# Transposed rows of maxima through the score banks of PSUM, in an attention kernel with a two-tile ring

**Trace summary.** One profiled execution on the slowest core, in us unless ns is written; L12 is line 12 of the kernel. 1 busy time (PEld: TensorE's weight loads), 2 busy tenths in 40 slices (PEclk: granted clock), 3 DMA queues, 4 the chain that ended last, 5 costly groups with the idle time before them and its releaser, 6 DMA issues.

```text
span 3224.3 us, 86493 instructions
## 1 busy us (share of the span) xinstructions
PE 3046.5 (94%) x37325; PEld 1190.5 (37%) x37325; DVE 2562.1 (79%) x2466; ACT 2384.1 (74%) x4610; POOL 813.9 (25%) x698
## 2 busy tenths in 40 slices
PE   4899999999999999999999999999999999999984
PEld 3122222223444444444444444444444444443431
DVE  7888888887877888877888877888887878887841
ACT  0078888887777777777777777777777777777783
POOL 1212232223233122222212222212222212223123
PEclk7589999999999999999999999999999999999997
DMA  6322222345343545343445453354444344534211
GB/s 177 101 62 63 71 90 69 92 90 116 94 83 93 103 90 112 93 95 85 91 90 112 98 107 78 81 103 99 107 97 83 93 95 89 112 93 82 58 31 35
DMA packets 166009, 291.11 MB, mean 90 GB/s; under 512 B 36727, under 2 KB 67083, under 8 KB 165478
## 3 DMA queue, kind: packets, MB, share of 16 engines
q1 hardware_dynamic: 165628, 285.59, 39.5%
HBM read 193.17 MB, written 92.31 MB: 89 GB/s over the span
## 4 chain that ended last, share of the span: by engine, by line
PE 81%; DVE 11%; ACT 4%; issue 2%; SPq 1%; DMA 1%; POOL 0%; ACTq 0%; POOLq 0%; DVEq 0%
PE acc L879 25%; PE sc L848 25%; PE ring L859 22%; DVE mx L1260 9%; PE sc L811 5%; ACT probs L967 3%; PE sc L808 2%; PE ring L829 2%; PE ring L839 0%; ACT ctx_t L999 0%; SPq L498 0%; DVE xhat L1237 0%; SPq L609 0%; DMA xt<-rest_t 0%; DVE stats L1216 0%
## 5 line engine op out<-in xcount | busy, mean ns | idle before, releaser
L1260 DVE TENSOR_REDUCE mx<-ring 128x1 f32<-128x1024 f32 x2048 | 2425.5, 1219 | 507.4 <-PE ring L859 499.8
L967 ACT ACTIVATE probs<-sc 128x512 f32<-128x512 f32 x4096 | 2155.6, 602 | 573.9 <-PE sc L848 569.1
L859 PE MATMUL ring<-k_aug,q_aug 96*32 96x512 bf16 (+1 forms) x13696 | 1560.1, 382 | 60.3 <-DVE mx L1260 46.5
L848 PE MATMUL sc<-q_aug,k_aug 99*32 99x512 bf16 (+1 forms) x13696 | 1527.4, 381 | 28.2 <-ACT probs L967 19.2
L879 PE MATMUL acc<-probs,v_sb 128*32 128x512 f32 x8192 | 1071.9, 595 | 3.8 <-ACT ctx_t L999 3.7
L848 PEld LDWEIGHTS sc<-q_aug,k_aug 99*32 99x32 bf16 (+1 forms) x13696 | 418.5, 95 | 899.3 <-ACT probs L967 539.7
L859 PEld LDWEIGHTS ring<-k_aug,q_aug 96*32 96x32 bf16 (+1 forms) x13696 | 411.3, 96 | 639.1 <-DVE mx L1260 344.6
L879 PEld LDWEIGHTS acc<-probs,v_sb 128*32 128x32 f32 x8192 | 236.4, 110 | 230.7 <-issue 72.8
L439 POOL CAST msp<-mx 128x32 bf16<-128x32 f32 x64 | 13.5, 211 | 1201.8 <-DVE mx L1260 1201.8
L1042 POOL TENSOR_TENSOR ctx_t<-ctx_t,rden_b 128x2048 f32<-128x2048 f32 x32 | 145.8, 4555 | 673.5 <-DMA rden_b<-rdens 673.5
L985 ACT ACTIVATE q<-sc,w_a 128x512 f32<-128x512 f32 x110 | 75.6, 687 | 45.4 <-PE sc L811 43.9
(11 more groups left out here) (114 smaller groups left out, 930.4 us busy)
## 6 DMA issues: line engine op xcount, KB each, us to landing
k_aug<-parts_k SPq DMA_DIRECT2D x300, 128.0 KB
q_aug<-parts_q SPq DMA_DIRECT2D x300, 128.0 KB
parts_k<-ksp SPq DMA_DIRECT2D x32, 768.0 KB, 4.5
parts_q<-qsp SPq DMA_DIRECT2D x32, 768.0 KB, 3.6
xv<-xt SPq DMA_DIRECT2D x32, 512.0 KB, 5.4
res_sb<-resid SPq DMA_DIRECT2D x32, 512.0 KB, 6.6
rden_b<-rdens SPq DMA_DIRECT2D x256, 64.0 KB, 2.3
xk<-xt SPq DMA_DIRECT2D x31, 512.0 KB, 3.7
```

Source lines behind the costliest of these rows:

```text
L848: last = pe.matmul(bank[m, :], k_aug[rows, g % 2, h, 128 * kc + m.start:128 * kc + m.stop], q_aug[rows, g % 2, h, 512 * qh:512 * qh + 512] ...
L859: last = pe.matmul(region[m, half, :], q_aug[rows, par, h, 128 * qb + m.start:128 * qb + m.stop], k_aug[rows, par, h, 512 * half:512 * hal ...
L967: act.activation(probs[:, n % PRING, score_head(g, j), :], bank, ACT.Exp).then_inc(s["exp_done"], 1)
L1260: dve.tensor_reduce(mx[:, u // 32, u % 32 // 4, h:h + 1], region, AX.XY, ALU.max).then_inc(free, 1)
```

**Old kernel.**

| | us |
|---|---|
| median of 3 executions | 3227.87 (3226.01 to 3229.38) |
| the profiled execution's own time, and its span | 3226.82, 3224.3 |
| TensorE busy (PE) | 3046.5 (94%) |
| VectorE busy (DVE) | 2562.1 (79%) |
| ScalarE busy (ACT) | 2384.1 (74%) |
| GpSimd busy (POOL) | 813.9 (25%) |
| VectorE's maxima, 2048 reductions, mean 1.219 | 2425.5 |
| ScalarE's exponentials, 4096, mean 0.602 | 2155.6 |

**Reference program.**

```python
w = jax.nn.softmax(jnp.einsum('bshd,bzhd->bhsz', q, k) / jnp.sqrt(DV), axis=-1)   # first attention
vw = jnp.einsum('bhsz,bzhd->bshd', w, v).reshape(b, s, NHEADS * DV)
out = vw @ Wo.T + bo
...
for c in range(NUM_NOD):                                                           # the cell
    q = ew[c, 0] * (nodes[in_q] @ We[eq] + be[eq])
    k = ew[c, 1] * (nodes[in_k] @ We[ek] + be[ek])
    v = ew[c, 2] * (nodes[in_v] @ We[ev] + be[ev])
    o = _mha(q, k, v, Wq[c], Wk[c], Wv[c], Wo[c])
    nodes[c] = act_w[c] * o + q
out = _layernorm(nodes[NUM_NOD - 1], ln_g, ln_b)
```

**Change tried.** The `mrow` uses leave the list of the ring and enter that of the score banks, at the head of their slot. TensorE claims a score bank for the eight transposes and signals `scores_ready`; ScalarE copies out of that bank and signals `exp_done`; the DMA queue waits for `exp_done`. Slot, order on TensorE and order on ScalarE stay.

```diff
 def ring_uses(g):
...
-        uses += first_chores(g, n) + tiles[0] + mid_chores(g, n) + tiles[1]
+        uses += tiles[0] + chores(g, n) + tiles[1]
...
+def maximum_rows(g, n):
+
+    return [("mrow", 1)] * (n == AT_MROW1 and has_b(g)) + [("mrow", 0)] * (n == AT_MROW0 and has_max(g))
...
 def sc_uses(g):
...
-        uses += scores[:2] + projections(g, n) + scores[2:]
+        uses += maximum_rows(g, n) + scores[:2] + projections(g, n) + scores[2:]
...
             def mrow_move(g, pair, hg, par, done, before):
 
-                evacuated(sp, g, pair, ("mrow", hg))
+                sc_emptied(sp, g, pair, ("mrow", hg))
...
+            def maximum_row(g, pair, use):
+                kind, hg = use
+                done = value("mrow", g, pair, 1 if hg else 1 + has_b(g))
+                pe.wait_ge(s["m_split"], done)
+                bank = sc_claim(pe, g, pair, use)
+                for k in range(NB):
+                    last = pe.matmul(bank[32 * (k // 2):32 * (k // 2) + 3 * GROUP, 128 * (k % 2):128 * (k % 2) + 128],
+                                     msp[:, hg, k].rearrange("p a h -> p (a h)"), identb[:, :], start=True, stop=True)
+                last.then_inc(s["scores_ready"], 1)
...
-                if kind == "mrow":
-                    done = value("mrow", g, pair, 1 if hg else 1 + has_b(g))
-                    pe.wait_ge(s["m_split"], done)
-                    region = claim(pe, g, pair, use)
-                    for k in range(NB):
-                        last = pe.matmul(region[32 * (k // 2):32 * (k // 2) + 3 * GROUP, 0, 128 * (k % 2):128 * (k % 2) + 128],
-                                         msp[:, hg, k].rearrange("p a h -> p (a h)"), identb[:, :], start=True, stop=True)
-                    last.then_inc(s["ring_full"], 1)
-                elif kind == "out":
+                if kind == "out":
...
-                        for use in (first_chores, mid_chores)[half](g, n):
-                            chore(g, pair, use)
-                        if half:
+                        if half == 0:
+                            for use in maximum_rows(g, n):
+                                maximum_row(g, pair, use)
+                        else:
+                            for use in chores(g, n):
+                                chore(g, pair, use)
                             for use in projections(g, n):
                                 projection(g, pair, use)
...
-                elif use[0] == "mrow":
-                    region, free = filled(act, g, pair, use)
-                    act.activation(mrow_sb[0:96 + 3 * GROUP, use[1], :], region[0:96 + 3 * GROUP, 0, 0:S // 4],
-                                   ACT.Copy).then_inc(free, 1)
+
+            def maximum_row(g, pair, use):
+                bank = sc_filled(act, g, pair, use)
+                act.activation(mrow_sb[0:96 + 3 * GROUP, use[1], :], bank[0:96 + 3 * GROUP, 0:S // 4], ACT.Copy).then_inc(s["exp_done"], 1)
 
             def body(g, pair):
                 for n in range(SLOTS):
-                    for use in first_chores(g, n):
-                        chore(g, pair, use)
+                    for use in maximum_rows(g, n):
+                        maximum_row(g, pair, use)
```

More of the change, by code:

```diff
@@ L144, in chores @@
     out = []
-    if n == AT_MROW1 and has_b(g):
-        out.append(("mrow", 1))
     if n == AT_OUT and has_out(g):
@@ L150, in chores @@
         out.append(("t1", 0))
-    if n == AT_MROW0 and has_max(g):
-        out.append(("mrow", 0))
     if n == AT_T2 and tail(g) == "mid":
@@ L971, in body @@
                             projected(g, pair, use)
-                    for use in mid_chores(g, n):
+                    for use in chores(g, n):
                         chore(g, pair, use)
```

**Estimate beforehand.** TensorE was taken to set the pace away from the first steps, VectorE being scarce in the paired ones. Savings of 27 and 6.5 us, summed as 33 us, gave 3195 us, 8 in 10 between 3186 and 3212.

**Outcome.** The kernel now needs 1.1% less time.

The changed kernel takes 3195.27 us, median of 4 runs (3194.48 to 3198.30), beside 3228.62 us of the kernel before on the same chip (3226.01 to 3230.73): ratio 0.9894, 95% interval 0.9882 to 0.9907, a gain of 1.1%. The profiled execution's span is 3192.0 us, 32.3 us under that of before.

A forecast was written before the change was run, and what follows sets the result against it.

The forecast's parts named there:

- The main cause: Transposes take one of the ring's two tiles, so the next maximum needs the tile VectorE still reads; 0.4 to 0.6 us each.
- The ordinary steps: Slots with a transposed row outside the seven paired steps: some 49 x 0.55 = 27 us saved.
- the 0.1 to 0.3 us that was left to them: In slots with transposes: the transposes stay and keep 0.1 to 0.3 us of their own.
- Room in the score banks: ScalarE's 0.38 us copy and 2.06 us of exponentials fit a 2.60 us slot; banks come free before TensorE asks.
- The way to a slower kernel: Three score banks too few: TensorE waits about 0.8 us at each of 62 rows, about 3243 us; slower 0.03.
- The paired steps: Seven steps with VectorE scarce, 0.62 us of waiting at the same place: 13 x 0.5 = 6.5 us saved.

**Why the prediction was right, and where its terms were not.**

The prediction was 3195 us (3186 to 3212) for a kernel of 3228; measured were 3195.27 us, 1.1% less. The main cause is the one it named. The transposes of the maxima took one of the two tiles of VectorE's ring, so the next maximum had to go into the tile that VectorE was still reading, and in the slot shown TensorE stood idle 0.39 us before it and started it 0.58 us later than it does after the change. That the turn alone is the cost is shown: with the transposes in a score bank and only the empty claim of a ring tile put back, freed while the transposes run, the kernel took 3228.32 us, 0.9996 of the kernel before, and the wait of 0.39 us was there again. Each row pays for itself: with one of the two rows moved, the ordinary slots of that row saved 13.6 us and those of the other under 0.1 us.

The ordinary steps, put at 49 slots of 0.55 us, 27 us: right, and 1.5 us too small in the sum. The slots fell from 3.31 to 2.72 us (a few from 3.17 or 3.52), 28.5 us in 48 slots, 0.59 us each. What the transposes themselves cost is at the lower end of the 0.1 to 0.3 us that was left to them: 2.72 against 2.61 us of a plain slot.

Room in the score banks, which the prediction expected everywhere: right in the ordinary steps. ScalarE's copy of 0.38 us and its four exponentials, 2.05 us together, follow one another without a pause, and while maxima are being taken no score in a slot with a transposed row waits for a bank. The way to a slower kernel, 0.8 us for a bank at each row, is seen nowhere; TensorE's waits for a bank rose from 19.2 to 23.0 us in all. In the paired steps (the first seven, in which score and maximum matmuls run side by side) the room was not quite enough, as follows.

The paired steps, put at 13 places of 0.5 us, 6.5 us: the term that failed. It rested on one row with a wait of 0.62 us (at 575.03 in the kernel before), taken as typical. That slot lies in a step in which VectorE also takes the statistics of the tail, as in this line of the same slot before:

```profile
573.37 0.48 DVE L1216 BATCH_NORM_STATS2 stats<-xtok 128x6 f32<-128x128 f32 x2
```

Three of the seven steps have these statistics. In two of them the slot of row 0 and the next together lasted 6.08 us before and 5.29 or 5.30 after; in the third, the last paired step, they gave 0.28 us. In the four others the slot lasted 2.60 us before and 2.57 after, and the next one 2.62 and 2.45. The slots of row 1 hardly moved (0.15 us in six). In the plain paired slots with a row the wait for VectorE was 0.13 us, and after the change one of 0.17 us for a score bank stands in the same slot:

```profile
342.66 0.39 PE L841 MATMUL sc<-q_aug,k_aug 51*128 51x512 bf16 x1 [0.17 <-ACT probs L963]
```

So there a shorter wait than was counted was saved, and another came in its place. (VectorE, called the scarce engine in these steps, was busy 73.5 of the 81.5 us from 258.5 to 340 before, TensorE 77.0; which of the two sets the pace there was not tested.) The paired steps gave 2.8 us, and 1.4 us of that were lost again at the start of the next step: 1.4 us net. That the statistics make the wait longer was not tested alone.

What the sum had no term for. First, the change moves the number of uses of the score banks in a step, and each step starts at bank 0 whatever bank was used last. In the cell's steps 136 uses became 138, so that the first score no longer takes the bank just filled: the first slots saved 2.6 us. In the paired steps 134 became 136, and the first score now waits for the last exponential: six slots, 15.16 us before and 16.52 after, 1.4 us lost. With the banks used in turn over the whole program, the kernel before got the first gain without any change of the rows, and the changed kernel lost the loss; both too small for the clocked times, plain in the traces. Second, a wait for a load cost the profiled execution of the changed kernel 3.7 us more than that of the kernel before. Most of this is the time at which the load happened to land; but 0.55 us of the longer wait come from the change, since the shorter slots ahead of it bring TensorE there sooner (last section). Third, the other slots came out 2.8 us shorter by scattered stalls, whose cause stays open. They scatter in every trace: slot 23 of iteration 25 lasted 3.55 us before, 2.89 after, and between 3.36 and 4.65 in the four other kernels; and in the changed kernel with its banks in turn the same slots saved 0.9 us, not 2.8. So little of the 2.8 us can be put down to the change.

So the total met the forecast to 0.3 us partly by luck: the main term was right but 1.5 us too small, the paired term was 3.7 us too large (6.5 for 2.8), and of what nobody had counted 2.6 and 2.8 us gained and 1.4 and 3.7 us lost nearly cancelled. Part of these belongs to the one profiled execution, and not to the median.

The Trainium skill, "Perfetto Trace Analysis", section Optimization Strategy, says that the same gap coming back on the engine that should be saturated can mean that there is not enough PSUM for the next tile. This case agrees in part: a wait of about 0.4 us came back in 48 slots of the saturated engine; but no tile was added, only the order in which the tiles are taken was put right. The Trainium skill, on the same page, section Matmuls, advises to rotate independent matmul groups through different banks, so that emptying one overlaps with filling the next; the first slots show it, 0.96 us from products to first score with the bank just filled against 0.86 us with the banks in turn.

**What to carry to other kernels.**

In a rotation of two buffers an odd guest can cost the overlap, however soon it is gone: after it the next user meets the buffer that is still being read. In the ordinary slots here, where VectorE reads for 2.36 of 2.61 us, that was 0.59 us a turn; in the plain paired ones with row 0, 0.2 us with the slot behind. Put such guests into the rotation with the most slack (here three banks whose reader is busy 2.06 of 2.60 us), and look whether a wait comes up there, as it did in the paired steps. And a rotation that starts anew in each step should be counted: the number of uses modulo the number of buffers decides how long the first use of the next step waits (136 uses of three banks cost 0.1 us at the start of an ordinary step, 138 nothing).

**What the runs showed of the hardware.**

A wait for one load differs much from trace to trace. In iteration 9 the projection of slot 2 waits for the last of seven loads; the queue issues the first of them 4.5 to 4.8 us behind a store that it has to wait for. These are the lines of the waits of the kernel before, of the changed one, and of the kernel before with the banks in turn (the three others waited 0.5, 1.0 and 3.6 us):

```profile
PE sc L811 <- DMA res_sb<-resid: 0.3, 1, 0.3
```

```profile
PE sc L812 <- DMA res_sb<-resid: 2.4, 1, 2.4
```

```profile
PE sc L806 <- DMA res_sb<-resid: 4.4, 1, 4.4
```

The longest is in a kernel whose rows go the old way, so the change is not what makes such a wait long: counted from the last products of iteration 8, the load landed 8.2 us later in the kernel before, 9.7 in the changed one, and 8.2 to 12.2 in the four others. But the change has a share. TensorE is ready for the projection 7.92 us after those products before and 7.37 after, because slots 0 and 1 became shorter; 0.55 us of the 2.1 us of longer waiting are these. What is saved ahead of such a wait is given back in it.

And the wait costs more than itself, as the stretches before and behind it show in the changed kernel (busy times of PE, PEld, DVE, ACT and POOL, then the granted clock, the share of the DMA engines, GB/s):

```profile
990.00:995.00 5.00, 2.62 (x34) 0.96 (x23) 3.01 (x3) 2.48 (x5) 0.00 (x0) 1.00 1.09 162
995.00:1000.00 5.00, 5.00 (x36) 1.41 (x38) 1.22 (x1) 2.46 (x4) 2.21 (x2) 0.66 1.11 135
```

```profile
994.37 2.42 PE L812 MATMUL sc<-xk,w_a 128*128 128x512 f32 x4 [2.38 <-DMA res_sb<-resid]
996.72 0.62 PE L841 MATMUL sc<-q_aug,k_aug 99*32 99x512 bf16 x4
997.12 0.64 PE L852 MATMUL ring<-k_aug,q_aug 96*32 96x512 bf16 x4
997.55 0.64 PE L841 MATMUL sc<-q_aug,k_aug 99*32 99x512 bf16 x4
```

After 2.38 us in which TensorE stood, up to 994.37, the granted clock of 995 to 1000 is 0.66 in the mean, a mix of full speed (2.4 GHz) and the lower level (1.2 GHz): from 996 to 999 it is 0.50. There score and maximum matmuls follow each other at 0.40 to 0.43 us instead of 0.22, and the projection takes 2.42 us. In the kernel before, with a wait of 0.30 us at the same place, it took 1.98 us and the clock stayed at 1.00; so it did after the wait of 1.02 us in the changed kernel with its banks in turn. The 2.1 us more of waiting became 3.7 us in the slots.
